# Fetching 12 of 20 units' sampling positions by DMA in a deformable-attention and mixture-of-experts kernel

## The chip, the cores and the metric

The kernel runs on all 8 cores of one Trainium2 chip. Each core takes 8 of the 64 batch elements and never talks to the others. The time of a run is the device time of the slowest core, in microseconds (us), and the time of a kernel is the median over its runs. One execution is taken by the hardware profiler. Its views show the slowest core, core 4 here.

Engines: PE is TensorE (PEld its weight loads), DVE is VectorE, ACT is ScalarE, POOL is GpSimd, SP is SyncE, which here only issues DMAs.

## The reference, cut to what matters

```
xn  = layernorm(x)                          # x: 64 x 256 x 256
K, V = ctx @ Wk.T + bk, ctx @ Wv.T + bv     # ctx: 64 x 120 x 256, 16 heads of 16
Qp  = xn @ Wq.T + bq
off = Qp @ Woff.T + boff                    # 16 heads x 5 points for each query
pos = mod(ref + off + loc, len - 1);  ix = (pos * 120/119) - 0.5
i0  = floor(ix);  w1 = ix - i0;  w0 = 1 - w1      # linear interpolation, zero outside
sk, sv = 0.5 * (w0 * K[i0] + w1 * K[i0+1]), the same for V
attn = softmax(Qp/4 . sk over the 5 points);  ctx = sum(attn * sv)
x = x + ctx @ Wo.T + bo
x = x + sum over the best 2 of 8 experts of router weight * (layernorm(x) @ We[e].T + be[e])
```

## The kernel before, in words

**Gathering without an index.** The interpolated gather is a product of matrices. The keys and values of a batch are turned into differences of neighbouring rows (`dkv`, 128 rows, L935), and a sampled row is the sum of these differences weighted by clip(ix + 1 - row, 0, 1), one weight for each of the 128 rows. So for each query the kernel needs, on 128 partitions, its position less the row number, clamped to 0..1.

**Units.** A batch has 16 heads x 5 points = 80 (head, point) pairs, worked on four heads at a time: 20 units, each a tile of 128 partitions x 1024 columns (4 heads x 256 queries). For each unit:

- *spread* (PE, L1286): four matmuls take the position rows (`pos`, held as three bf16 parts, 3 x 40 rows and a row of ones) to 128 partitions of PSUM, with the row number subtracted by the table `spread`. Two tiles `spread_ps` of two PSUM banks each take turns, so spread u waits for the reader of u - 2.
- *clamp*: either by DVE in one instruction (`unit`, L856) or by ACT in two, `relu` (L685, from PSUM to SBUF) and `cap` (L692, in place). DVE takes the units of `EARLY_DIRECT` (10 of 20) in batches 0 and 1, and those of `DIRECT` (7 of 20) in the others. The result lies in one of `CB = 4` buffers `clip`.
- *gather* (PE, L1302): four matmuls with 32 output rows each. Two units share the one bank `gather_ps`. ACT copies a full pair to `gathered` (*gather_out*, L699), and the next pair may begin then.
- POOL multiplies a pair by the queries (*times_q*, L624).

**The rest of a batch.** Ahead of its units: layernorm of x, a transpose, the offsets (L1389), the arithmetic of the positions on DVE and ACT (L895 to L928; `ix` is written at L728) and their split into `ix_hi`, `ix_mid`, `ix_lo`. SP copies the three parts into `pos` (`positions`, L528). Also the keys and values (L1396) and the queries (L1412). Behind its units: scores (L1339), softmax on DVE and ACT, the split weights copied into `pr_part` by three DMAs (`head_weights`), ten pairs of attention weights times values (L1323, L985), their sums on POOL (L633), the projection (L1353), then the mixture of experts: layernorm, transpose, router (L1430), gates, and 8 expert jobs (L1454, L1459) whose products DVE (L1107) and ACT (L787) weigh. The jobs go through one bank `expert_ps` while there is gathering left, so that each waits for the reader of the last; for the last three batches three more banks, free by then, are used (`free_ps`).

**Order.** Every engine has its own queue of instructions, and semaphores link them. The order on each is written by hand through a table: `PLAN` gives each stage a moment in units of a batch (20 to a batch, so that batch n's stage lies at 20 n + moment), `DIFFER` changes it for single batches, and each engine walks `MOMENTS` and issues what is due. Batches overlap: while batch n is gathered, batch n - 1 is at its softmax, n - 2 at its values and n - 3 at its experts. SP's DMAs (loads, positions, head weights, stores) are ordered by the same table.

**Setup.** SP issues all loads on its one queue (L505). DVE, PE and ACT then build the statics: `wpos` (Wq times Woff, L1468), `lens` and `base`, the split of Wq (L1137), `dbias`, the split of the expert weights (L1170, L652, L800). PE's first instructions wait for all of `pos_w_loads`, among them the small loads of `bq_sb`, `boff_sb` and `mask_sb`. DVE's statics stand at fixed moments (`SETUP_POSITIONS` and others).

## Time and profile before

| | us |
|---|---|
| median of 3 runs | 477.39 (476.36 to 479.58) |
| the profiled execution | 477.05 |
| its span on core 4, first to last instruction | 475.2 |
| span of the other cores | 467.9 to 473.8 |

The execution's own time is its span and 1.85 us around it. The windows used below are cut by what the kernel does: 0 to 34 us is setup (the first gather starts at 34.65), 34 to 122 the gathering of batches 0 and 1 with little behind it, 122 to 373 the stretch in which gathering, attention and experts overlap, and 373 to 475 the end.

### The profile page before, as it was taken

Reading aid. Unit: us, or ns where it says so; the run is one execution under the profiler, and the core shown is the slowest. Engines: PE = TensorE matmul, PEld = TensorE weight load, DVE = VectorE, ACT = ScalarE, POOL = GpSimd, SP = SyncE. Lnnn points to the kernel's source line nnn. Section 1 sums busy time; section 2 is a strip of 40 time slices with the busy share of each in tenths; the row PEclk is TensorE's granted clock in tenths of the full one; section 3 lists DMA queues with packets and bytes.
Section 4 is the critical chain, followed back from the end, with each engine's and each line's share of the span. In section 5 each row is a group of like instructions: output and inputs, shape, how many; then the busy total and the mean of one; then the engine's idle time right before and its main releaser. Section 6 shows DMA issues by size and latency. Waiting matters only on the chain.

```text
span 475.2 us, 11035 instructions; the slowest of 8 cores (467.9 to 475.2 us)
## 1 busy us (share of the span) xinstructions
PE 398.7 (84%) x3440; PEld 253.5 (53%) x3440; DVE 334.3 (70%) x663; ACT 294.8 (62%) x427; POOL 265.4 (56%) x229
## 2 busy tenths in 40 slices
PE   1567879889778969989998899989988998789785
PEld 1344446445345536556566567545655564556553
DVE  1576865975976856778875968687566758879743
ACT  0349799988699548767859596958684782201110
POOL 2116664556846654559736946687368638327223
PEclk9989899999899989999999999999999999997988
DMA  7940010010020000200120002000200000010000
GB/s 179 329 126 1 5 41 2 19 59 1 8 72 0 2 2 16 61 3 1 34 67 1 3 6 63 2 2 3 63 3 24 8 26 3 7 48 23 2 22 22
DMA packets 16029, 16.16 MB, mean 34 GB/s; under 512 B 5230, under 2 KB 14862, under 8 KB 15718
## 3 DMA queue, kind: packets, MB, share of 16 engines
q1 hardware_dynamic: 15974, 15.47, 11.0%
q8 instruction: 29, 0.48, 0.4%
q14 instruction: 26, 0.21, 0.1%
HBM read 11.40 MB, written 2.10 MB: 28 GB/s over the span
## 4 chain that ended last, share of the span: by engine, by line
PE 50%; issue 17%; DVE 16%; ACT 10%; POOL 2%; DMA 2%; SPq 1%; DVEq 1%; ACTq 0%; POOLq 0%
PE expert_ps L1459 10%; PE gather_ps L1302 10%; PE spread_ps L1286 10%; ACT clip L685 4%; PE spread_ps L1459 4%; PE misc L1353 3%; DVE clip L856 3%; PE misc L1396 3%; ACT clip L692 3%; DVE prod_v L985 2%; PE misc L1412 2%; PE expert_ps L1454 2%; PE misc L1323 2%; PE misc L1339 2%; DMA bq_il_sb<-in_bq_il 2%
## 5 line engine op out<-in xcount | busy, mean ns | idle before, releaser
L624 POOL TENSOR_TENSOR prod_k<-gathered,q_il 128x512 f32<-128x512 f32 x80 | 105.8, 1329 | 77.6 <-ACT gathered L699 53.5
L685 ACT ACTIVATE clip<-spread_ps 128x1024 f32<-128x1024 f32 x98 | 100.7, 1027 | 32.8 <-PE spread_ps L1286 32.2
L1286 PE MATMUL spread_ps<-pos,spread 128*128 128x256 bf16 x640 | 96.1, 276 | 17.4 <-DVE clip L856 12.6
L692 ACT ACTIVATE clip<-clip 128x1024 f32<-128x1024 f32 x98 | 104.4, 1065 | 3.2
L1302 PE MATMUL gather_ps<-clip,dkv 128*32 128x256 f32 x1280 | 89.1, 393 | 8.4 <-ACT clip L692 5.6
L633 POOL TENSOR_TENSOR sum_v<-sum_v,prod_v 128x512 f32<-128x512 f32 x56 | 73.3, 1318 | 40.8 <-DVE prod_v L985 40.5
L856 DVE TENSOR_SCALAR clip<-spread_ps 128x1024 f32<-128x1024 f32 x62 | 75.2, 1212 | 19.8 <-PE spread_ps L1286 19.8
L1286 PEld LDWEIGHTS spread_ps<-pos,spread 128*128 128x128 bf16 x640 | 54.8, 99 | 61.7 <-issue 55.0
L699 ACT COPY gathered<-gather_ps 128x512 f32<-128x512 f32 x80 | 46.9, 586 | 28.5 <-PE gather_ps L1302 28.2
L1302 PEld LDWEIGHTS gather_ps<-clip,dkv 128*32 128x32 f32 x1280 | 34.5, 110 | 41.7 <-issue 29.5
L1459 PE MATMUL expert_ps<-we_hi,mx_lo 128*128 128x512 f32 x92 | 46.8, 509 | 0.0
L985 DVE TENSOR_TENSOR prod_v<-misc,gathered 128x512 f32<-128x512 f32 x56 | 38.2, 682 | 10.5 <-PE misc L1323 10.3
L1107 DVE SCALAR_TENSOR_TENSOR acc<-expert_ps,gate,acc 128x256 f32<-128x256 f32 x59 | 28.4, 482 | 21.5 <-PE expert_ps L1459 17.5
L1459 PE MATMUL expert_ps<-we_lo,mx_hi 128*128 128x512 f32 x92 | 37.7, 410 | 0.0
L1459 PE MATMUL expert_ps<-we_hi,mx_hi 128*128 128x512 f32 x92 | 37.6, 409 | 0.0
L1323 PE MATMUL misc<-pr_part,weigh 128*128 128x256 bf16 x140 | 27.5, 279 | 9.3 <-DVE prod_v L985 6.2
L641 POOL TENSOR_TENSOR stream<-stream,part 128x512 f32<-128x512 f32 x16 | 20.6, 1289 | 24.5 <-ACT part L787 24.1
L1323 PEld LDWEIGHTS misc<-pr_part,weigh 128*128 128x128 bf16 x140 | 11.5, 100 | 21.5 <-issue 19.9
L1454 PE MATMUL expert_ps<-be_rows,pick 96*128 96x512 bf16 x46 | 18.3, 397 | 4.1 <-DVE acc L1107 2.5
L1339 PE MATMUL misc<-prod_k,cons 128*32 128x160 f32 x512 | 21.5, 303 | 0.0
L768 ACT COPY mx_t<-expert_ps 128x512 f32<-128x512 f32 x8 | 4.8, 595 | 26.9 <-PE expert_ps L1423 26.9
L1353 PE MATMUL misc<-wo_sb,sum_v 128*128 128x256 f32 x64 | 17.5, 404 | 4.6 <-DVE sum_v L1000 4.6
(141 smaller groups left out, 662.0 us busy)
## 6 DMA issues: line engine op xcount, KB each, us to landing
x_sb<-in_x SPq DMA_DIRECT2D x8, 256.0 KB, 3.1
gathered<-in_we SPq DMA_DIRECT2D x1, 2048.0 KB, 16.0
stream<-in_x SPq DMA_DIRECT2D x8, 256.0 KB, 2.8
out<-stream SPq DMA_DIRECT2D x8, 256.0 KB, 2.2
spread<-in_spread SPq DMA_DIRECT2D x1, 1280.0 KB, 9.3
ctx_sb<-in_ctx SPq DMA_DIRECT2D x8, 120.0 KB, 3.0
pr_part<-pr_parts SPq DMA_DIRECT2D x24, 40.0 KB, 1.9
wkv_sb<-in_wkv SPq DMA_DIRECT2D x1, 512.0 KB, 6.8
```

Source lines behind the costliest of these rows:

```text
L624: nc.gpsimd.tensor_tensor(prod_k[:, u:u + 2, :], gathered[b.par][:, u:u + 2, :], q, ALU.mult).then_inc(prod_k_done, 1)
L633: nc.gpsimd.tensor_tensor(s, s, prod_v[:, (m - HP) % VB, :], ALU.add).then_inc(sum_v_done[m % HP], 1)
L685: nc.scalar.activation(clip[:, u % CB, :], spread_ps[u % 2][:, :], ACT.Relu, bias=1.0, scale=-1.0).then_inc(relu_done, 1)
L692: nc.scalar.activation(c, c, ACT.Relu, bias=1.0, scale=-1.0).then_inc(cap_done, 1)
L699: nc.scalar.copy(flat(gathered[b.par][:, u:u + 2, :]), gather_ps[:, :]).then_inc(gathered_done, 1)
L856: nc.vector.tensor_scalar(clip[:, u % CB, :], spread_ps[u % 2][:, :], 0.0, 1.0, ALU.max, ALU.min).then_inc(direct_done, 1)
L985: nc.vector.tensor_tensor(into, weights_ps(b, m), flat(gathered[b.par][:, 2 * m:2 * m + 2, :]), ALU.mult).then_inc(prod_v_done, 1)
L1286: mm = nc.tensor.matmul(spread_ps[u % 2][:, j * Q:(j + 1) * Q], spread[:, h % HALF * NK + k, :], pos[b.par][:, h // HALF, :], start=True, ...
L1302: mm = nc.tensor.matmul(gather_ps[32 * j:32 * j + 32, u % 2 * Q:(u % 2 + 1) * Q], dkv[b.par][:, 32 * h:32 * h + 32], clip[:, u % CB, j * Q ...
L1323: mm = nc.tensor.matmul(weights_ps(b, m)[:, u % 2 * Q:(u % 2 + 1) * Q], weigh[:, u % HG, :], pr_part[:, :, u // HG, :], start=True, stop=True)
L1353: mm = nc.tensor.matmul(misc[0][:, t * D:(t + 1) * D], sum_v[:, p, t * P:(t + 1) * P], wo_sb[:, p, :], start=(p == 0), stop=(p == HP - 1))
L1459: mm = nc.tensor.matmul(job_ps(b, j), xs[:, d, t * P:(t + 1) * P], ws[:, d, EJ * c * OUT_D:EJ * (c + 1) * OUT_D], start=False, stop=(n == ...
```

## The change

- **Positions by DMA.** Eight units of a batch (`DIRECT` = 1, 4, 6, 9, 11, 14, 16, 19, in every batch) keep the way over PE: spread, then one DVE instruction (`bound`). The twelve others (`RAMPED`) have no spread. SP stores 48 rows of `ix` to DRAM (`store_ix`), and for each ramped unit fetches one contiguous row of 4 KB to all 128 partitions (`fetch`, a source with step 0): 512 KB written for each of 96 units. ACT's `relu` then reads SBUF in place, with the row number as bias, and `cap` follows as before.
- **Rows permuted.** The 80 position rows are reordered, so that those of the direct units come first and each ramped unit's four lie together. Woff's columns are reordered on the chip by 22 small POOL copies (`rows_done`), and boff's by 11 small DMAs. `pos` has one half instead of two, filled by one DMA instead of three; `spread` has 32 tables instead of 40.
- **Buffers.** `clip` becomes `clip_d` (2) and `clip_r` (6). One tile `spread_ps` instead of two; the freed banks make two `gather_ps` and two `expert_ps`, used in turn.
- **Loads and statics.** Mask, biases and router loads (16 DMAs) go to ACT's queue, Woff and Wq come ahead of the constants, `tables` behind the expert weights, and `cons` is split. The statics of setup are given moments in the table like any stage. `pows` and `epsilon` are set by memset. `be_sb` moves to other memory.
- **Orders.** `PLAN` and `DIFFER` are new throughout, with an entry for each of the batches 0 to 7.

```diff
+DIRECT = (1, 4, 6, 9, 11, 14, 16, 19)
+RAMPED = tuple(u for u in range(UNITS) if u not in DIRECT)
-CB = 4
+CD = 2
+CR = 6
-    "spread": tuple(range(0, 20)), "relu": tuple(range(0, 20)), "ramp": tuple(range(0, 20)),
-    "cap": tuple(u + 0.75 for u in range(0, 20)),
+    "spread": (1, 3.5, 5.25, 11, 14, 16, 18, 18.5), "bound": (2.25, 3.75, 6.5, 11, 12.75, 15.25, 16, 17.25),
+    "fetch": (-16, -14.5, -13.75, -11, -10.5, -1.25, -0.5, -0.5, 1.25, 2.25, 4.25, 4.5),
+    "relu": (-2.25, 0, 0.75, 2.25, 7.25, 9, 9.25, 10, 10.5, 11.25, 16.25, 18.25),
+    "cap": (0.25, 2.25, 5.5, 5.75, 7.75, 9.75, 9.75, 11.5, 15.25, 15.5, 16.75, 18.75),
...
-        spread_ps = [ps(f"spread_ps{i}", GH * Q) for i in range(2)]
-        gather_ps = ps("gather_ps", 2 * Q)
-        expert_ps = ps("expert_ps", EJ * OUT_D)
+        spread_ps = ps("spread_ps", GH * Q)
+        gather_ps = [ps(f"gather_ps{i}", 2 * Q) for i in range(2)]
+        expert_ps = [ps(f"expert_ps{i}", EJ * OUT_D) for i in range(2)]
...
             load_x(Batch(0))
+            load([(woff_sb, woff), (wq_sb, wq)], wq_loaded)
             load(norm_loads, norm_loaded)
             load(pos_w_loads, pos_w_loaded)
             load_ctx(Batch(0))
             load(kv_w_loads, kv_w_loaded)
-            load(tables_loads, tables_loaded)
+            load([(flat(spread[:, :, :]), spread_d.bitcast(BF16))], spread_loaded)
+            load([(wq_il_sb, wq_il)], wq_il_loaded)
             load_x(Batch(1))
             load_ctx(Batch(1))
+            load(moe_loads, moe_loaded)
             load([(we_sb, we)], we_loaded)
-            load(moe_loads, moe_loaded)
+            load(tables_loads, tables_loaded)
...
+                sp.dma_start(pos[b.par][0:3 * DROWS, :], ix_parts[0:DROWS, :, :]).then_inc(pos_loaded[b.par], 16)
+            def store_ix(b):
+                sp.wait_ge(ix_done, b.n + 1)
+                if b.has(2):
+                    sp.wait_ge(gather_full, UNITS * (b.n - 1))
+                sp.dma_start(bass.AP(units_ix.tensor, b.par * NR * GH * Q, [[Q, NR * GH], [1, Q]]), ix[DROWS:POS, :]
+                             ).then_inc(ix_stored[b.par], 16)
+            def fetch(b, u):
+                if u == RAMPED[0]:
+                    sp.wait_ge(ix_stored[b.par], 16 * (b.pair + 1))
+                clip_free(sp, b, u)
+                sp.dma_start(clip_of(b, u), bass.AP(units_ix.tensor, (b.par * NR + (ROW_UNITS.index(u) - ND)) * GH * Q, [[0, P], [1, GH * Q]])
+                             ).then_inc(fetched[place(b, u) % CR], 16)
...
+            for g, k, step, count in RUNS:
+                given = woff_sb.rearrange("p (c h j k l) -> p c h j k l", c=DC, h=2, j=GH, l=2)[:, :, g % 2, :, :, g // 2]
+                for c in range(DC):
+                    into = woff_rows[:, c * POS + first:c * POS + first + GH * count].rearrange("p (k j) -> p k j", j=GH)
+                    nc.gpsimd.tensor_copy(into, given[:, c, :, k:k + step * (count - 1) + 1:step].rearrange("p j k -> p k j")
+                                          ).then_inc(rows_done, 1)
...
             def relu(b, u):
-                act.wait_ge(spread_full, UNITS * b.n + u + 1)
-                if b.has(1) or u >= CB:
-                    act.wait_ge(gather_full, UNITS * b.n + u + 1 - CB)
-                nc.scalar.activation(clip[:, u % CB, :], spread_ps[u % 2][:, :], ACT.Relu, bias=1.0, scale=-1.0
+                act.wait_ge(fetched[place(b, u) % CR], 16 * (place(b, u) // CR + 1))
+                nc.scalar.activation(clip_of(b, u), clip_of(b, u), ACT.Relu, bias=rowc(R_RAMP), scale=-1.0
                                      ).then_inc(relu_done, 1)
...
+            def bound(b, u):
+                dve.wait_ge(spread_full, place(b, u) + 1)
+                clip_free(dve, b, u)
+                nc.vector.tensor_scalar(clip_of(b, u), spread_ps[:, :], 0.0, 1.0, ALU.max, ALU.min).then_inc(bound_done, 1)
...
             def spread_out(b, u):
-                if b.has(1) or u >= 2:
...
+                if place(b, u):
+                    pe.wait_ge(bound_done, place(b, u))
...
             def gather(b, u):
-                if u % 2 == 0 and (b.has(1) or u >= 2):
-                    pe.wait_ge(gathered_done, UNITS // 2 * b.n + u // 2)
+                if u % 2 == 0 and pair >= 2:
+                    pe.wait_ge(gathered_done, pair - 1)
```

`clip_free` makes the writer of a clip buffer wait for the gather that read its last contents: two direct units back for `clip_d`, six ramped units back for `clip_r`.

## Rows read from the trace of the kernel before

**Rows 1.** The page: busy time of each engine, then the chain that ended last, by engine.
```profile
PE 398.7 (84%) x3440; PEld 253.5 (53%) x3440; DVE 334.3 (70%) x663; ACT 294.8 (62%) x427; POOL 265.4 (56%) x229
...
PE 50%; issue 17%; DVE 16%; ACT 10%; POOL 2%; DMA 2%; SPq 1%; DVEq 1%; ACTq 0%; POOLq 0%
```

**Rows 2.** Windows by stage: busy us and instructions of each engine, clock, DMA share, GB/s.
```profile
core 4: us, PE busy (x) PEld busy (x) DVE busy (x) ACT busy (x) POOL busy (x), PEclk, DMA share, GB/s
0.00:34.00 34.00, 14.42 (x59) 10.61 (x60) 15.47 (x46) 7.71 (x13) 5.03 (x14) 0.95 0.77 221
34.00:122.00 88.00, 73.13 (x799) 41.63 (x797) 62.87 (x85) 76.54 (x105) 54.41 (x41) 0.97 0.06 18
122.00:373.00 251.00, 227.51 (x2087) 145.36 (x2087) 184.01 (x371) 183.75 (x263) 158.73 (x136) 0.98 0.07 21
373.00:475.00 102.00, 83.66 (x500) 55.94 (x497) 71.94 (x164) 26.81 (x47) 47.26 (x40) 0.92 0.06 19
```

**Rows 3.** Windows of line 1286 alone (the spread matmuls), the same stages.
```profile
34.00:122.00 88.00, 29.15 (x200) 17.11 (x200) 0.97 0.06 18
122.00:373.00 251.00, 59.90 (x394) 33.55 (x394) 0.98 0.07 21
373.00:475.00 102.00, 5.02 (x36) 2.92 (x34) 0.92 0.06 19
```

**Rows 4.** Groups of instructions by line: busy us, mean ns of one, idle before them, releasers.
```profile
L692 ACT ACTIVATE clip<-clip 128x1024 f32<-128x1024 f32 x98 | 104.4, 1065 | 3.2
L685 ACT ACTIVATE clip<-spread_ps 128x1024 f32<-128x1024 f32 x98 | 100.7, 1027 | 32.8 <-PE spread_ps L1286 32.2 <-issue 0.2
L856 DVE TENSOR_SCALAR clip<-spread_ps 128x1024 f32<-128x1024 f32 x62 | 75.2, 1212 | 19.8 <-PE spread_ps L1286 19.8
...
L574 POOL COPY pows<-cons 128x1 f32<-128x1 f32 x2 | 0.4, 183 | 3.8 <-DMA cons<-in_cons 3.8
```

**Rows 5.** Waits from 122 to 373 us: total us, times, longest.
```profile
ACT clip L685 <- PE spread_ps L1286: 27.6, 21, 3.1
...
ACT gathered L699 <- PE gather_ps L1302: 19.9, 13, 3.7
...
DVE acc L1107 <- PE expert_ps L1459: 8.8, 9, 1.8
...
PE spread_ps L1286 <- DVE clip L856: 7.5, 7, 3.6
```

**Rows 6.** DMA issues: count, KB of each, median us from issue to landing.
```profile
x_sb<-in_x SPq DMA_DIRECT2D x8, 256.0 KB, 3.1
gathered<-in_we SPq DMA_DIRECT2D x1, 2048.0 KB, 16.0
...
wkv_sb<-in_wkv SPq DMA_DIRECT2D x1, 512.0 KB, 6.8
...
prod_k<-in_be SPq DMA_DIRECT2D x1, 192.0 KB, 13.9
```

**Rows 7.** Windows, 12 to 24 us alone, while the loads run (columns as in rows 2).
```profile
12.00:24.00 12.00, 6.87 (x25) 4.59 (x24) 6.43 (x21) 4.23 (x7) 1.27 (x1) 1.00 1.03 330
```

**Rows 8.** Timeline of setup: start us, duration us, engine, line, what.
```profile
10.46 1.96 PE L1468 MATMUL misc<-prod_k 128*128 128x80 f32 x8 [10.46 <-DMA mask_sb<-in_mask_t]
...
15.32 0.45 SPq L505 DMA_DIRECT2D prod_k<-in_be  x1
...
22.87 0.48 DVE L918 SCALAR_TENSOR_TENSOR z<-below,lens,rest 80x256 f32<-80x256 f32 x1
...
23.44 0.60 ACT L728 ACTIVATE below<-z,cons 80x256 f32<-80x256 f32 x1 [0.48 <-DVE z L918]
...
34.65 1.07 PE L1302 MATMUL gather_ps<-clip,dkv 128*32 128x256 f32 x16
```

**Rows 9.** Timeline near 123 us: one DVE instruction while POOL works.
```profile
123.36 1.32 POOL L598 TENSOR_TENSOR stream<-stream,bo_sb 128x512 f32<-128x512 f32 x1
123.65 1.31 DVE L918 SCALAR_TENSOR_TENSOR z<-below,lens,rest 80x256 f32<-80x256 f32 x1
```

**Rows 10.** Timeline of ACT: its last copy of a gathered pair.
```profile
395.04 0.58 ACT L699 COPY gathered<-gather_ps 128x512 f32<-128x512 f32 x1 [2.36 <-PE gather_ps L1302]
```

More of the change, by code:

```diff
@@ L62 @@
 BIAS_ROWS = 96
-C_ID, C_DIFF, C_SCORE = 0, P, 2 * P
-C_ROW = C_SCORE + 2 * REP * 32
-C_IOTA = C_ROW + 8
-C_ALL = C_IOTA + NE
-R_SCALE, R_SHIFT, R_ONE, R_LESS, R_POW, R_EPS = range(6)
-S_LOC, S_ONES = 0, Q
-S_ALL = S_ONES + P
-def direct(b):
-    return EARLY_DIRECT if b.n < len(STARTING) else DIRECT
-def by_act(b):
-    return [u for u in range(UNITS) if u not in direct(b)]
+C_ID, C_DIFF, C_ROW = 0, P, 2 * P
+C_SCORE = C_ROW + 16
+C_ALL = C_SCORE + 2 * REP * 32
+R_SCALE, R_SHIFT, R_ONE, R_LESS, R_POW, R_EPS, R_RAMP = range(7)
+S_LOC, S_ALL = 0, Q
 def constants():
@@ new lines @@
+        "spread": (-4.25, 0.25, 4.75, 5.75, 11.25, 12.5, 15.75, 19.25),
+        "bound": (0.25, 1.5, 8.25, 9.5, 12.5, 12.75, 15.25, 16.25),
+        "fetch": (-27, -18.75, -15.5, -13.5, -11.5, -11.25, -8.5, -2.5, -1, -0.5, 1.5, 1.5),
+        "relu": (-2, 0.5, 1.75, 4, 5.75, 6, 7, 8.25, 11, 15, 15, 18.75),
+        "cap": (0.25, 0.5, 3.5, 4.75, 6.5, 10.25, 11, 11.75, 14.75, 15.75, 16.5, 20),
+        "gather": (2.75, 3.5, 3.75, 6, 9.5, 12.25, 13.5, 13.5, 18.75, 21),
+        "gather_out": (3, 5.25, 6.5, 7.75, 15, 15.5, 16, 17.5, 21.25, 23.25),
@@ new lines, in place, with clip_of, clip_free @@
+        def place(b, u):
+            return ND * b.n + DIRECT.index(u) if u in DIRECT else NR * b.n + RAMPED.index(u)
+        def clip_of(b, u):
+            return clip_d[:, place(b, u) % CD, :] if u in DIRECT else clip_r[:, place(b, u) % CR, :]
+        def clip_free(eng, b, u):
+            kind, buffers = (DIRECT, CD) if u in DIRECT else (RAMPED, CR)
+            if place(b, u) >= buffers:
+                before, which = divmod(place(b, u) - buffers, len(kind))
+                eng.wait_ge(gather_full, UNITS * before + kind[which] + 1)
@@ L468, in job_ps, with job_bank, last_job @@
+        def job_bank(b, j):
+            return j % (len(expert_ps) if gathers(b) else len(job_banks))
         def job_ps(b, j):
-            at = 0 if gathers(b) else j % (1 + len(free_ps))
-            return expert_ps[:, :] if at == 0 else free_ps[at - 1]
+            return job_banks[job_bank(b, j)]
+        def last_job(b, bank):
+            return max(j for j in range(JOBS) if job_bank(b, j) == bank)
         def job_out(eng, b, j):
@@ L1444, in expert @@
                         pe.wait_ge(we_lo_done, WE_PIECES)
[L1445 to L1453 removed]
+                bank = job_bank(b, j)
+                earlier = [i for i in range(j) if job_bank(b, i) == bank]
+                if earlier:
+                    job_out(pe, b, earlier[-1])
+                elif bank >= len(expert_ps) and gathers(Batch(b.n - 1)):
+                    pe.wait_ge(bound_done, ND * B)
+                elif bank and b.has(1):
+                    job_out(pe, Batch(b.n - 1), last_job(Batch(b.n - 1), bank))
                 nc.tensor.matmul(job_ps(b, j), pick[:, c, :], be_rows[:, :], start=True, stop=False)
```

598 lines of the change are left out of this document (371 added, 227 removed).

## The prediction

> **What bounds the kernel now.** I read the page first, for the busy shares and the chain that ended last: TensorE is busy 84% of the span and is half of the chain, twice as much as VectorE and ScalarE together [rows 1]. Shares over the whole span mix stages, so the windows by stage come next [rows 2]. The reader is to see four different kernels in them. In setup (0 to 34 us) no engine is full and the DMA engines are. From 34 to 122 us ScalarE is the fullest, 76.5 of 88 us (87%), with TensorE at 73.1 (83%). From 122 to 373 us TensorE has 227.5 of 251 us (91%), while VectorE and ScalarE stand at 184 each (73%) and GpSimd at 159 (63%). At the end (373 to 475 us) TensorE has 82% and VectorE 71%, and ScalarE is nearly out of work. The waits of the long stage say the same from the other side: ScalarE's `relu` waited 27.6 us for spread matmuls and its copies 19.9 us for gathers, while TensorE waited only 7.5 us for VectorE's clamps [rows 5]. Everyone waits for TensorE there.
>
> **What the change removes.** The spread matmuls alone take 29.2, 59.9 and 5.0 us of TensorE in the three stages [rows 3]; 12 of 20 units lose them, so TensorE loses 0.6 of that: 17.5, 35.9 and 3.0 us, 56 in all. In the long stage it falls to 191.6 us.
>
> **What ScalarE and VectorE get.** A ramped unit costs ScalarE 1.027 + 1.065 = 2.09 us, a direct one costs VectorE 1.21 us [rows 4]. After the change `relu` reads SBUF; the row nearest to that is `cap`, SBUF to SBUF, so I take 1.065 for both, 0.04 more for each of 96. By batch: in batches 0 and 1 ScalarE goes from 10 units to 12 (4 units more in all, 8.4 us, and 1 us for the slower read), VectorE from 10 to 8 (4.8 us less in all). From batch 2 on ScalarE goes from 13 units to 12 and VectorE from 7 to 8. In the long stage, some 5 batches, ScalarE has 183.8 - 5 x 2.09 + 60 x 0.04 = 175.7 us, VectorE 184.0 + 5 x 1.21 = 190.1. So TensorE (191.6) and VectorE (190.1) are level, and ScalarE is close. What TensorE gives up can be used only as far as these two follow. VectorE can't be packed as tightly as its busy time says: the same instruction of line 918 took 0.48 us with GpSimd idle and 1.31 us beside a GpSimd instruction [rows 8, 9], and a shorter stage puts the same GpSimd work beside less time.
>
> **The long stage.** If 191.6 us of TensorE were packed at its old 91%, the stage would take 211 us; if the two level engines reach only 78%, 245. I take 86%, near what ScalarE reached from 34 to 122 us as the fullest engine (87%), since the buffers help: two `gather_ps` let the next pair start before the copy of the last, two `expert_ps` remove most of VectorE's 8.8 us of waits for expert products [rows 5], and six `clip_r` let ScalarE work ahead. 191.6 / 0.86 = 223; the second expert bank I put at -2: 221 us, 30 less.
>
> **34 to 122 us.** ScalarE was the fullest, and gets 9.4 us more of it for batches 0 and 1, against units that can be clamped as early as their positions land. 86 us at 92% would be 93, but VectorE and TensorE (73.1 - 17.5 = 55.6 us) have room, and experts' work can move up. Bounds 84 (nothing of ScalarE's growth is felt and 4 us of its waits go) and 97; I take 91, 3 more.
>
> **The end.** 102 us with 3.0 us of spreads gone and one more pair of banks in use for batches 5 and earlier; the last three batches had four banks before as well. The last copy of a pair is at 395 us [rows 10], and the 80 us behind it hold attention, projection and experts of the last batches, whose steps this change only reorders. Bounds 92 and 104; I take 98.
>
> **Setup.** TensorE's first instruction waited for `mask_sb` until 10.46 us [rows 8]. Mask and biases now come over ScalarE's queue (16 issues of some 0.45 us each, by SP's row; ScalarE had nothing to do until 12.5 us, so these cost nothing). In their place stand the 22 GpSimd copies of `woff_rows`: at the 0.183 us of the nearest copy [rows 4] 4.0 us, at twice that 8, behind Woff and Wq at about 6 us, so TensorE starts at 10 to 14 us. Against it, VectorE's statics no longer stand behind the split of Wq. `ix` of batch 0 was ready at 24.0 us [rows 8]; now 21 to 26. It must then go to DRAM and back over SP's queue, which still holds expert weights and tables: `be_sb` was issued at 15.3 and took 13.9 us to land, that is at 29.2 [rows 6, 8], and nearly the same bytes are to be moved. A first fetch lands at 31 to 34 us, `relu` and `cap` take 2.1, and the first gather starts at 34 to 37 instead of 34.65. I take 1 us more: 35. The positions by SP's other parts cost less than before, one DMA in place of three.
>
> **The DMAs.** 96 fetches of 512 KB are 50 MB beside 15.5 now. While the loads ran, all queues moved 330 GB/s [rows 7]: 1.6 us for a fetch, 19 us for a batch whose period will be some 44. That is hidden, and 3.1 us to land for 256 KB [rows 6] plus 0.8 for the other half is less than the 20 us that six buffers give. The other bound is 131 GB/s, of the expert weights (2048 KB in 16.0 us), or 4.0 us for each [rows 6]; it is not hidden, and is the second rival below. I take a value near the first, as the rows of a fetch are 4 KB long and contiguous like the weights' that ran in that window. SP's time is no bound: 12 issues of 0.45 us for a batch. But SP waits in order: a fetch that waits for its buffer holds back `positions`, `head_weights`, loads and stores queued behind it, and for those ScalarE, TensorE and VectorE wait in turn.
>
> The Trainium skill (DMA: Bandwidth & Descriptors, section "Latency and other measured facts") has a row that speaks against my value: copies whose streams walk HBM in lock step at large powers of two fell to 103 GB/s from over 200, an effect of sharing memory channels as it infers. Sixteen DMA engines reading the same 4 KB at the same time could be a case of it. By its 103 GB/s a fetch would be an estimated 5.1 us. No row of this trace has a source with step 0, so none shows it.
>
> **Sum.** 35 + 91 + 221 + 98 = 445 us of span, and 1.85 around it: 447. The profiled execution is 0.3 us under the median of the runs, so both stand at 477 to within the spread. TensorE would then be busy 341 of 445 us (77%). Its clock was granted at 0.92 to 0.98 of 2.4 GHz in stages where it was busy 82 to 91% [rows 2], and at 83% it still had 0.97, so I add nothing for the clock.
>
> **Rivals.**
> *Better packing.* VectorE and TensorE reach 91% in the long stage (211 us, less 2) and the end takes 94: 35 + 88 + 209 + 94 + 2 = 428. For: TensorE reached 91% with one bank fewer. Against: it was alone at the limit, now two are. Chance 0.15.
> *The freed time isn't used.* Units still leave at the pace of ScalarE, whose 2.1 us for each ramped unit and copies stand in one order with everything else, and of GpSimd behind it. The long stage keeps 247 us, the others as forecast: 473, at the edge of no change (within 1% is about what a measurement of this kernel can tell from none). For: ScalarE's waits for spreads were only 27.6 us. Against: those waits are just what goes. Chance 0.11.
> *Fetches set the pace (slower).* Fetches run at the 131 GB/s of the row above, one after another: 96 x 4.0 = 384 us from 33 on, 4 us for the last unit's clamp and gather, and the 80 us that lay behind the last gather: 33 + 384 + 4 + 80 + 2 = 503. The point from which it decides: the last gather is at 395 now, so a fetch above (395 - 37) / 96 = 3.7 us loses. For: eight cores fetch at once, each row is read 128 times, and one queue holds all. Against: 330 GB/s was moved with all eight cores loading. The skill's 103 GB/s is the same rival at a higher price. Chance 0.14.
> That a step of the change does nothing isn't likely: the matmuls are counted.
>
> **Chances and range.** Forecast 0.60, better packing 0.15, no use 0.11, slower 0.14. Faster by over 1%: 0.60 + 0.15 + 0.02 of the third; within 1%: 0.09; slower: 0.14. The bounds of the stages around the forecast give 430 to 470; the range takes in most of the second and third case and leaves out the fetches: 427 to 473.
>
> **What would show it.** Line 1286 with 256 matmuls instead of 640, and TensorE busy near 341 us. Spread waits of ScalarE gone, with waits for DMAs `units_ix` in their place under 10 us in all; fetches landing in 3 to 5 us at a DMA share near 0.4 in the long stage. The three busiest engines within a few per cent of each other there. VectorE's mean per instruction slightly up. The first gather at 34 to 37 us. Wrong would be: landings above 8 us and ScalarE's `relu` waiting for them in every batch (third rival), or a last gather still near 390 us with ScalarE or GpSimd over 85% (second).

## The result, and the profile after

The changed kernel took 446.14 us (median of 4 runs, 441.01 to 473.5) beside 478.49 us for the kernel before in the same comparison: a ratio of 0.9278 [0.9194, 0.9362], faster. The forecast was 447 us. A second comparison on another chip gave 448.05 against 477.28, 0.9365 [0.9331, 0.94]. Some executions are slower, most of them with a lower granted clock on one die (the 473.5 us above); the medians include them, but the ratios and the differences between kernels below don't. The execution shown below took 444.39 us; its slowest core, core 7, spans 442.8.

The page after, to read beside [rows 1]: busy time, the chain that ended last, and the DMA queue of SP with its bytes and its share.

```profile
PE 355.8 (80%) x3056; PEld 222.1 (50%) x3056; DVE 318.2 (72%) x664; ACT 294.4 (66%) x423; POOL 266.9 (60%) x249
...
q1 hardware_dynamic: 28383, 65.26, 48.3%
...
PE 47%; issue 16%; DVE 15%; ACT 12%; DMA 5%; ACTq 2%; DVEq 1%; POOLq 0%; SPq 0%; POOL 0%
```

TensorE issued 384 matmuls fewer and lost 43 us of busy time. DMA has risen from 2 to 5% of the chain, and the page puts 3 of these 5 down to one load, `bq_sb`.

Windows by stage, cut at the same work as [rows 2]: the kernel before had copied 24 gathered pairs by 122 us and 74 by 373, this one by 136 and 354.5. Columns as in rows 2.

```profile
0.00:49.00 49.00, 17.46 (x67) 11.30 (x69) 14.44 (x45) 8.78 (x15) 7.39 (x34) 0.99 0.60 177
49.00:136.00 87.00, 63.23 (x672) 31.58 (x676) 52.86 (x84) 82.29 (x107) 52.70 (x41) 0.85 0.68 206
136.00:354.50 218.50, 203.42 (x1894) 129.78 (x1885) 185.72 (x379) 183.69 (x265) 161.99 (x137) 0.99 0.56 171
354.50:443.00 88.50, 71.72 (x436) 49.42 (x434) 65.20 (x159) 19.59 (x38) 44.83 (x39) 0.93 0.07 23
```

The stages are 49, 87, 218.5 and 88.3 us long; forecast were 35, 91, 221 and 98. The long stage is 32.5 us shorter than before and the end 14, and setup is 15 us longer. So the total is right because a miss of 14 us in setup meets misses of 4, 2.5 and 10 the other way. The 14 us are those of the slowest core: the first gather starts at 38.3 to 49.0 us on the eight cores (43.3 in the mean), and started at 32.8 to 34.9 (34.1) in the kernel before.

Line 1473 alone, the spread matmuls, in the middle stages, to read beside [rows 3]:

```profile
49.00:136.00 87.00, 13.18 (x76) 6.67 (x76) 0.85 0.68 206
136.00:354.50 218.50, 24.87 (x163) 13.98 (x164) 0.99 0.56 171
```

Groups of instructions, after: the ramped units' `relu` and `cap`, VectorE's clamp, the spread matmuls, and two DMA issues.

```profile
L867 ACT ACTIVATE clip_r<-clip_r,cons 128x1024 f32<-128x1024 f32 x96 | 109.3, 1152 | 7.6 <-DMA clip_r<-units_ix 7.6
L873 ACT ACTIVATE clip_r<-clip_r 128x1024 f32<-128x1024 f32 x96 | 100.2, 1061 | 0.9 <-ACT clip_r L867 0.4
L1039 DVE TENSOR_SCALAR clip_d<-spread_ps 128x1024 f32<-128x1024 f32 x64 | 77.8, 1216 | 25.1 <-PE spread_ps L1473 24.4
...
L1473 PE MATMUL spread_ps<-pos,spread 128*128 128x256 bf16 x256 | 40.8, 284 | 7.8 <-DVE clip_d L1039 7.3
...
clip_r<-units_ix SPq DMA_DIRECT2D x96, 512.0 KB, 5.1
gathered<-in_we SPq DMA_DIRECT2D x1, 2048.0 KB, 19.3
```

ScalarE's waits for spreads (27.6 us in the long stage before, [rows 5]) are gone; what took their place, over the whole span, is 7.6 us of waits for fetches. A fetch lands 5.1 us after its issue.

Where setup went, from the timeline of core 7 (start us, duration us, engine, line, what; in brackets the idle time before it and its releaser), to read beside [rows 8]:

```profile
1.78 8.54 ACTq L855 DMA_DIRECT2D boff_sb<-in_boff_col  x11
...
7.26 2.90 POOL L743 COPY prod_k<-prod_k 128x8 f32<-128x8 f32 x22 [6.06 <-DMA prod_k<-in_wq]
...
10.31 1.96 PE L1662 MATMUL misc<-prod_k 128*128 128x80 f32 x8 [10.31 <-POOL prod_k L743]
10.35 0.41 ACTq L859 DMA_DIRECT2D bq_sb<-in_bq_col  x1
...
23.74 0.67 PE L1667 MATMUL misc<-bq_sb,prod_k 128*80 128x1 f32 x4 [11.47 <-DMA bq_sb<-in_bq_col]
...
24.72 0.15 DVE L1314 TENSOR_TENSOR bpos<-misc,boff_sb 80x1 f32<-80x1 f32 x1 [11.54 <-PE misc L1667]
...
35.51 0.60 ACT L912 ACTIVATE below<-z,cons 80x256 f32<-80x256 f32 x1 [1.57 <-DVE z L1102]
...
48.98 1.08 PE L1492 MATMUL gather_ps<-clip_r,dkv 128*32 128x256 f32 x8 [1.31 <-ACT clip_r L873]
```

The 22 copies were quick (2.9 us), and TensorE's first product started as before. Then it waited 11.5 us for `bq_sb`: 1 KB, issued on ScalarE's queue behind the eleven parts of `boff_sb`, which took that queue 8.5 us to issue. Issued at 10.35 us, while weights, tables and the 2 MB of experts' weights were in flight from SP's queue, it landed only 13.3 us later. The three small loads behind it on that queue (1 KB and twice 8 KB) took 11.9 to 13.6 us as well. Positions need `bq_sb`, so `ix` was done at 36.1 us instead of 24.0, and the first gather came at 49 instead of 34.65. On cores 0, 1, 3, 4 and 6 of the same execution `bq_sb` was issued by 9.0 us and landed near 16; on 2, 5 and 7, issued at 10.4 to 12, it landed at 22 to 24.

That load is not all of the delay. On the five cores where it landed near 16 us the biases of the positions (`bpos`) were done about as early as before (16.6 to 17.8 us, before 14.4 to 16.7), but `ix` only at 28.0 to 29.2 and the first gather at 38.3 to 43.4. From `bpos` to `ix` core 0 took 11.4 us, where 8.0 had been enough. Its timeline shows what came in between: ScalarE's table load of 1.28 us, which used to run at 12.5 us before anything waited for it, now stands at 18.5 in front of the copy of x's transpose, and VectorE splits Wq and takes the statistics of x (24.3 to 27.2 us) between two steps of the positions.

The last copy of a pair ([rows 10] before) is 28 us earlier, and 76 us lie behind it where 80 did:

```profile
366.63 0.59 ACT L883 COPY gathered<-gather_ps 128x512 f32<-128x512 f32 x1 [0.61 <-PE gather_ps L1492]
```

### The profile page after: what moved, and what is told of

Same layout as the page of the kernel before. It is cut to its first block, busy times and chain, and to the rows that moved or that the text cites. A ratio compares the mean times of both kernels' runs of the same rounds, so it can differ in the third digit from the quotient of the medians.

```text
span 442.8 us, 10320 instructions; the slowest of 8 cores (430.2 to 442.8 us)
## 1 busy us (share of the span) xinstructions
PE 355.8 (80%) x3056; PEld 222.1 (50%) x3056; DVE 318.2 (72%) x664; ACT 294.4 (66%) x423; POOL 266.9 (60%) x249
## 3 DMA queue, kind: packets, MB, share of 16 engines
q1 hardware_dynamic: 28383, 65.26, 48.3%
## 4 chain that ended last, share of the span: by engine, by line
PE 47%; issue 16%; DVE 15%; ACT 12%; DMA 5%; ACTq 2%; DVEq 1%; POOLq 0%; SPq 0%; POOL 0%
PE expert_ps L1653 12%; PE gather_ps L1492 11%; ACT clip_r L867 4%; PE spread_ps L1473 4%; PE misc L1532 4%; ACT clip_r L873 3%; PE misc L1514 3%; DMA bq_sb<-in_bq_col 3%; DVE prod_v L1172 3%; DVE clip_d L1039 2%; PE expert_ps L1648 2%; PE spread_ps L1653 2%; ACTq L855 2%; DMA clip_r<-units_ix 2%; ACT gathered L883 2%
## 5 line engine op out<-in xcount | busy, mean ns | idle before, releaser
L867 ACT ACTIVATE clip_r<-clip_r,cons 128x1024 f32<-128x1024 f32 x96 | 109.3, 1152 | 7.6 <-DMA clip_r<-units_ix 7.6
L873 ACT ACTIVATE clip_r<-clip_r 128x1024 f32<-128x1024 f32 x96 | 100.2, 1061 | 0.9 <-ACT clip_r L867 0.4
L1039 DVE TENSOR_SCALAR clip_d<-spread_ps 128x1024 f32<-128x1024 f32 x64 | 77.8, 1216 | 25.1 <-PE spread_ps L1473 24.4
L1492 PE MATMUL gather_ps<-clip_r,dkv 128*32 128x256 f32 x768 | 62.7, 413 | 11.3 <-ACT clip_r L873 10.5
L1653 PE MATMUL expert_ps<-we_hi,mx_lo 128*128 128x512 f32 x104 | 52.5, 505 | 0.0
L1492 PE MATMUL gather_ps<-clip_d,dkv 128*32 128x256 f32 x512 | 42.9, 406 | 8.6 <-DVE clip_d L1039 5.4
L1473 PE MATMUL spread_ps<-pos,spread 128*128 128x256 bf16 x256 | 40.8, 284 | 7.8 <-DVE clip_d L1039 7.3
L1172 DVE TENSOR_TENSOR prod_v<-misc,gathered 128x512 f32<-128x512 f32 x56 | 38.3, 684 | 10.7 <-PE misc L1514 10.4
L1492 PEld LDWEIGHTS gather_ps<-clip_r,dkv 128*32 128x32 f32 x768 | 21.9, 114 | 35.7 <-issue 28.6
L1296 DVE SCALAR_TENSOR_TENSOR acc<-expert_ps,gate,acc 128x256 f32<-128x256 f32 x68 | 32.5, 480 | 8.2 <-PE expert_ps L1653 3.8
L1473 PEld LDWEIGHTS spread_ps<-pos,spread 128*128 128x128 bf16 x256 | 22.0, 100 | 28.6 <-issue 25.2
L1492 PEld LDWEIGHTS gather_ps<-clip_d,dkv 128*32 128x32 f32 x512 | 14.6, 113 | 24.1 <-issue 19.1
L1514 PEld LDWEIGHTS misc<-pr_part,weigh 128*128 128x128 bf16 x140 | 9.9, 100 | 27.6 <-issue 26.7
```

Source lines behind the costliest of these rows:

```text
L867: nc.scalar.activation(clip_of(b, u), clip_of(b, u), ACT.Relu, bias=rowc(R_RAMP), scale=-1.0).then_inc(relu_done, 1)
L873: nc.scalar.activation(clip_of(b, u), clip_of(b, u), ACT.Relu, bias=1.0, scale=-1.0).then_inc(cap_done, 1)
L1039: nc.vector.tensor_scalar(clip_of(b, u), spread_ps[:, :], 0.0, 1.0, ALU.max, ALU.min).then_inc(bound_done, 1)
L1172: nc.vector.tensor_tensor(into, weights_ps(b, m), flat(gathered[b.par][:, 2 * m:2 * m + 2, :]), ALU.mult).then_inc(prod_v_done, 1)
L1296: nc.vector.scalar_tensor_tensor(acc[:, t, :], product, gate[:, t, e:e + 1], acc[:, t, :], ALU.mult, ALU.add).then_inc(expert_done, 1)
L1473: mm = nc.tensor.matmul(spread_ps[:, j * Q:(j + 1) * Q], spread[:, GH * ROW_UNITS.index(u) + j, :], pos[b.par][:, :], start=True, stop=True)
```

## The experiments

Ratios are to the kernel before, timed on the same chip in the same comparison. The first four ran together (before: 477.28 us).

**after_again**, the changed kernel once more:

> The changed kernel as it is, as the yardstick for the runs beside it: 441 to 448 us, about 0.93 of the kernel before on the same chip, first gather at 45 to 49 us on the slowest core.

Measured: 448.05 us, 0.9365 [0.9331, 0.94], and a first gather at 48.2 us on the slowest core, core 0. This is the partner of the next three.

**bq_first**, the late load moved ahead:

```diff
...
+            act.dma_start(bq_sb[:, :], bq_col).then_inc(bq_loaded, 16)
...
-            act.dma_start(bq_sb[:, :], bq_col).then_inc(bq_loaded, 16)
```

> Theory: TensorE's second group of setup matmuls waits for the query bias, whose DMA is issued on ScalarE's queue behind 11 small bias DMAs at 10.4 us and lands at 23.7; all statics of the positions stand behind it. With the bias issued second on that queue it lands before 5 us, the first gather comes 7 to 10 us earlier (39 to 42 instead of 49), and the time falls by as much as the slowest core's delay, 4 to 9 us. Rival 1: the 11 small DMAs themselves are as late (VectorE's first static waits for them too), the wait only changes its name, and nothing is gained. Rival 2: ScalarE's order in the first two batches or the fetches behind the expert weights absorb an earlier start, and the time stays within 1%.

Measured: 442.55 us, 0.928 [0.9249, 0.9311], 4 us under after_again by the ratios. `bq_sb` is no longer waited for. On core 7 (timeline) the biases of the positions come at 15.33 us instead of 24.72 and the first gather at 38.05 instead of 48.98:

```profile
15.33 0.15 DVE L1314 TENSOR_TENSOR bpos<-misc,boff_sb 80x1 f32<-80x1 f32 x1 [2.30 <-DMA boff_sb<-in_boff_col]
...
38.05 1.08 PE L1492 MATMUL gather_ps<-clip_r,dkv 128*32 128x256 f32 x8 [1.37 <-ACT clip_r L873]
```

On cores 0, 3 and 5 the eleven issues are themselves late now: VectorE waits there for `boff_sb` until 21 to 22 us, and the first gather is at 45 to 46. So the theory held on five cores and the first rival on three, and the mean first gather moved only from 43.7 us (after_again) to 41.9. On core 7, where it moved most against after_again (49.08 to 38.05), 5.6 of 11.0 us are left at the last copy (362.97 against 368.58).

**spread_as_before**, the spread matmuls repeated two or three times for each direct unit, so that 640 run again, and all else as changed:

```diff
-                for j in range(GH):
+                for j in [j for _ in range(3 - place(b, u) % 2) for j in range(GH)]:
```

> Each direct unit's spread matmuls are done two or three times into the same place, so TensorE does 640 of them as before the change, with no new wait. Theory (the gain is TensorE's 384 matmuls fewer): TensorE is over 90% busy in the long stage already, so 38 us of matmuls between 136 and 354 us come back onto it, and the time rises by 25 to 40 us, to 470 to 485. Rival (the gain comes from orders and buffers): TensorE has 87 us of idle time, the additional matmuls go into it, and the time rises by under 10 us.

Measured: 472.34 us, 0.9879 [0.9844, 0.9913]: by the ratios 24.5 us more than after_again, of 30.3 that the change brought on this chip, and at the low end of what the theory gave. The group and the long stage of its profile:

```profile
L1473 PE MATMUL spread_ps<-pos,spread 128*128 128x256 bf16 x640 | 85.1, 282 | 8.4 <-DVE clip_d L1039 6.6
```
```profile
136.00:380.00 244.00, 233.96 (x2228) 157.47 (x2219) 192.41 (x391) 189.87 (x271) 166.33 (x141) 1.00 0.53 157
```

TensorE is at 96% of that stage: 30.5 us more of it in a stage about 25 us longer. Without the removed matmuls most of the gain is gone: with as many of them as before, all else in the change leaves 1.2%. That doesn't make the rest of the change worthless, as the next run shows.

**gather_wait_last**, the second gather bank without its use. For 45 of 79 pairs, those whose copy stands ahead of the next pair's gathers in the order, TensorE waits for the last pair's copy:

```diff
-                if u % 2 == 0 and pair >= 2:
+                if u % 2 == 0 and pair >= 1 and moment_of("gather_out", pair - 1) <= moment_of("gather", pair):
+                    pe.wait_ge(gathered_done, pair)
+                elif u % 2 == 0 and pair >= 2:
```

> For 45 of 79 pairs of units TensorE waits for the copy of the last pair before it gathers the next, as with one gather bank (the other 34 would lock the written order). Theory (the second bank is part of the gain): each such wait shows 0.6 to 1.2 us of TensorE time when it is the fullest engine, 45 x 0.8 = 36 us at most, of which I expect a third to appear: 8 to 15 us more. Rival (the second bank only makes the order possible): under 4 us more.

Measured: 463.84 us, 0.9714 [0.9692, 0.9735], by the ratios 16.7 us more than after_again, above every figure given. The waits for a bank, in this kernel and then in after_again (total us, times, longest):

```profile
PE gather_ps L1500 <- ACT gathered L889: 29.5, 21, 4.2
```
```profile
PE gather_ps L1492 <- ACT gathered L883: 5.2, 5, 2.0
```

24.3 us more of this wait cost 16.7 us of time. With the 24.5 us of the run before, this is more than the whole gain of 30.3: the two parts don't add up, each needs the other. The new orders, the second `expert_ps` and the six `clip_r` weren't tried alone.

The next four ran together (before: 478.56 us).

**host_rows**, `bq_sb` early, and the two statics of positions permuted by the host, so that neither the 22 copies nor the eleven parts are left:

```diff
-            load([(woff_sb, woff), (wq_sb, wq)], wq_loaded)
+            load([(woff_rows, woff), (wq_sb, wq)], wq_loaded)
...
-                act.dma_start(boff_sb[first:first + GH * count, :],
...
+            act.dma_start(boff_sb[:, :], boff_col).then_inc(boff_loaded, 16)
...
-        return w.reshape(2, ROWS, -1).transpose(1, 0, 2).reshape(POS, -1)
+        return w[[NK * (GH * (u % HG) + j) + u // HG for u in ROW_UNITS for j in range(GH)]]
```

> Woff and boff come from the host already in the new order of rows (as other weights do), so GpSimd's 22 copies and 10 of the 11 small bias DMAs go; the query bias is issued early too. Theory (setup is held up by the small loads): both biases land by 5 to 8 us on every core, VectorE's first static moves from 15 to 23 us to about 11 to 12, the first gather to 35 to 38 us on all cores, and the time is 5 to 9 us under the yardstick's 448, 2 to 4 under that of the run with the query bias alone. Rival (the fetches of batch 0 then stand behind the expert weights and tables on SP's queue until 32 us): the first gather stays at 38 or later and nothing more is gained.

Measured: 441.58 us, 0.923 [0.9199, 0.926], the fastest version of the study, 6 us under after_again by the ratios (on another chip). The biases of positions are done at 9.6 to 12.4 us on all cores, `ix` at 21.5 to 23.7, and the first gather starts at 35.3 to 39.5 (37.6 in the mean), where the forecast for the changed kernel had 34 to 37. The mean span of the eight cores was 438.6 us in after_again, 435.9 in bq_first and 434.4 here. `relu`'s waits for fetches grew to 16.9 us:

```profile
L853 ACT ACTIVATE clip_r<-clip_r,cons 128x1024 f32<-128x1024 f32 x96 | 109.3, 1149 | 16.9 <-DMA clip_r<-units_ix 16.9
```

**host_rows_we_act**, the 2 MB of experts' weights moved to ScalarE's queue as well:

```diff
-            load([(we_sb, we)], we_loaded)
...
+            act.dma_start(we_sb, we).then_inc(we_loaded, 16)
```

> The same, and the 2 MB of expert weights are loaded over ScalarE's queue behind the small loads, so they share the DMA engines with SP's queue instead of standing in it. Theory (a queue is served in order, two queues in turns): the first fetches land in about 4 us and the first gather moves another 2 to 4 us ahead of that kernel's. Rival: the DMA engines are full either way and the weights now come in the way of tables and constants: no change, or up to 3 us later.

Measured: 448.71 us, 0.939 [0.935, 0.9429], 7.7 us more than host_rows by the ratios. Median landing times of three loads, in host_rows and then here:

```profile
gathered<-in_we SPq DMA_DIRECT2D x1, 2048.0 KB, 16.6
spread<-in_spread SPq DMA_DIRECT2D x1, 1024.0 KB, 11.8
```
```profile
gathered<-in_we ACTq DMA_DIRECT2D x1, 2048.0 KB, 18.7
spread<-in_spread SPq DMA_DIRECT2D x1, 1024.0 KB, 19.6
```

A second queue brought no second bandwidth: it let the experts' weights, not needed yet, overtake what was. `spread` and `wq_il` took 8 and 7 us longer to land, and were issued 1.3 and 2.5 us later, as SP's issues grew longer too (0.62 us for `spread`, here 1.76). The first gather was at 40 to 45 us. The Trainium skill says so (DMA: Bandwidth & Descriptors, "Issuing engines are not separate DMA queues"): DMAs started by different engines end up on the same 16 DMA engines and interleave there. The rows agree.

**fetch_distinct**, where the changed kernel's fetches read 128 different rows of 4 KB instead of one row 128 times (the positions of ramped units are left out):

```diff
-                sp.dma_start(clip_of(b, u), bass.AP(units_ix.tensor, (b.par * NR + (ROW_UNITS.index(u) - ND)) * GH * Q, [[0, P], [1, GH * Q]])
+                sp.dma_start(clip_of(b, u), we[:, (ROW_UNITS.index(u) % 4) * GH * Q:(ROW_UNITS.index(u) % 4 + 1) * GH * Q]
```

> Each fetch reads 128 different rows of 4 KB (of the expert weights) instead of the same row 128 times, as many bytes to the same places; the positions of the 12 ramped units are left out by this. Rival (one row read by all DMA engines is slow, 131 GB/s or less): landings fall from 5.1 us well below 4 and DMA share from 48% to 40% or less. Theory (a source with step 0 costs nothing, the landing time is that of a filled queue): landings 4.8 to 5.6 us, share 46 to 50%, time within 1% of the yardstick's 448.

Measured: 448.71 us, 0.9376 [0.9334, 0.9417], beside 0.9365 for the changed kernel. The landing and the queue's share, against 5.1 us and 48.3% in the changed kernel's first profile and 5.7 us and 52.3% in after_again:

```profile
q1 hardware_dynamic: 28383, 65.26, 49.5%
...
clip_r<-in_we SPq DMA_DIRECT2D x96, 512.0 KB, 5.2
```

Reading one row 128 times costs nothing that shows.

**pool_little**, one execution, with two changes in the changed kernel: GpSimd multiplies 4 of 256 columns in its products of line 796 from batch 1 on (most of these scores are left out), and `relu` has a constant bias (the row numbers are left out).

```diff
-                nc.gpsimd.tensor_tensor(prod_k[:, u:u + 2, :], gathered[b.par][:, u:u + 2, :], q, ALU.mult
+                n = 4 if b.n else Q
+                nc.gpsimd.tensor_tensor(prod_k[:, u:u + 2, 0:n], gathered[b.par][:, u:u + 2, 0:n], q[:, :, 0:n], ALU.mult
...
-                nc.scalar.activation(clip_of(b, u), clip_of(b, u), ACT.Relu, bias=rowc(R_RAMP), scale=-1.0
+                nc.scalar.activation(clip_of(b, u), clip_of(b, u), ACT.Relu, bias=1.0, scale=-1.0
```

> From batch 1 on GpSimd multiplies 4 of 256 columns of each pair by the queries, and relu's bias is a constant: this leaves out most of the products with the queries and the row numbers. Theory (VectorE's instructions are stretched while GpSimd works, and the new orders keep the two apart better): VectorE's busy time falls from 318 to 295 to 308 us with the same instructions, most in those of the positions (line 1089 from 698 ns to under 600). Rival (the 16 us that VectorE lost in the change come from elsewhere): it stays within 5 us of 318. Of relu's 1152 ns where 1065 was forecast: with a constant bias it falls to 1060 to 1075 if the bias read is the cause, else it stays.

Measured: 442.37 us, once. Two rows of its groups:

```profile
L868 ACT ACTIVATE clip_r<-clip_r 128x1024 f32<-128x1024 f32 x96 | 100.2, 1058 | 5.8 <-DMA clip_r<-units_ix 5.8
```
```profile
L1058 DVE TENSOR_SCALAR xn<-x_sb,moments,rstd 128x256 f32<-128x256 f32 x16 | 7.6, 516 | 8.2 <-POOL rstd L753 8.2
```

The same `xn` took 756 ns in after_again. VectorE was busy 309.1 us against 318 to 320 in the changed kernel, short of the 295 to 308 expected and outside the rival's 5 us; its line 1089 (`rest`) fell from 698 to 596 ns. From the first gather to the last copy it is 312.6 us in the mean over the cores, against 317.7 and 320.5 in the two profiles of the changed kernel. One execution, and two edits at once: the sizes of the instructions are shown, the gain in time isn't.

The last four ran together (before: 476.83 us), all on host_rows.

**early_positions**, VectorE's positions of batch 0 ahead of the split of Wq, and two fetches issued ahead of the direct units' positions:

```diff
-        "setup_keep": -30, "setup_positions": -17, "setup_positions_out": -16, "setup_queries": -13, "setup_queries_hi": -13,
+        "setup_keep": -30, "setup_positions": -17, "setup_positions_out": -16, "setup_queries": -7, "setup_queries_hi": -8,
...
-        "position_below": -12.25, "position": -10.25, "position_hi": -9.5, "position_rest": -4.75,
+        "position_below": -13, "position_wrap": -12.5, "position": -10.25, "position_hi": -9.5, "position_rest": -4.75,
...
-        "store_ix": -52.5, "positions": -41.75,
+        "store_ix": -52.5, "positions": -18,
```

> host_rows, and for batch 0 VectorE finishes the positions before it splits Wq (which waits for a load until 20 us), and SP issues two fetches ahead of the positions' own DMA. Theory (the order on VectorE and SP is what now holds batch 0 back): ix is written at 17 to 19 us instead of 21 to 22, but the fetches still stand behind the expert weights and tables on SP's queue until about 29 us, so the first gather moves only 1 to 4 us, to 33 to 36, and the time falls by 1 to 3 us from 441.6. Rival: what stands in front is the queue alone: first gather and time unchanged.

Measured: 447.16 us, 0.9354 [0.932, 0.9389], worse than host_rows (0.923), where a gain of 1 to 3 us was expected. `ix` was done 1 to 3 us earlier, at 18.6 to 21.2 us. But on core 1, the slowest, its store of 48 KB, issued at 21.25 us behind the experts' weights and the tables, held SP until the first fetch was issued at 29.6. The 48 KB of `pos`, issued at 30.6 us behind two fetches, landed 9.1 us later, and its first user waited:

```profile
29.63 0.81 SPq L687 DMA_DIRECT2D clip_r<-units_ix  x2
30.63 0.72 SPq L672 DMA_DIRECT2D pos<-ix_parts  x1
...
39.83 1.01 PE L1459 MATMUL spread_ps<-pos,spread 128*128 128x256 bf16 x4 [11.25 <-DMA pos<-ix_parts]
```

The first gather was at 41 to 47 us instead of 35 to 39.

**weights_later**, early_positions with experts' weights and the tables issued behind the third fetch:

```diff
+                    if b.n == 0 and n == 2:
+                        load([(we_sb, we)], we_loaded)
+                        load(tables_loads, tables_loaded)
```

> The same, and the 2 MB of expert weights and the tables are issued after the third fetch of batch 0 instead of before the first. Theory (SP's queue is served in order): the first fetch lands 3 to 5 us after its issue at 21 us, the first gather starts at 28 to 31 us; the weights then come 10 us later, at 38 to 42 us, and VectorE stands at their split for some us, which costs part of it: 436 to 440 us in all. Rival: VectorE's wait for the weights takes all of it or more: 442 to 448.

Measured: 446.03 us, 0.9316 [0.928, 0.9351]: inside the rival's 442 to 448. The store was no longer held up (the first fetch is issued at 20.6 to 23.2 us), but the first fetches took 6.5 to 8.6 us to land where 3 to 5 were expected, `relu` began at 28.2 to 30.8, and TensorE's first spread waited for `pos` until 29.0 to 33.2. The first gather was at 34.9 to 39 us instead of 28 to 31. VectorE's wait for the experts' weights was 3.3 us on the slowest core.

**weights_later_split_later**, that with the split of the experts' weights six units later:

```diff
-        "setup_differences": -6, "setup_biases": 2, "setup_experts": (2, 3.25, 8.25, 12.75),
+        "setup_differences": -6, "setup_biases": 2, "setup_experts": (8, 9.25, 12.25, 14.75),
...
```

> The same with the split of the weights six units later in the order of VectorE, ScalarE and GpSimd, so that nobody waits for them. Theory: first gather at 28 to 31 us and the whole of it kept: 432 to 438 us. Rival (ScalarE is full from the first gather on and batch 0's work only spreads out): 439 to 443.

Measured: 452.83 us over all seven executions, 0.9358 [0.9318, 0.9398] from only two of them (445.57 and 447.38 us): no gain, and on little ground.

**relu_constant**, host_rows with `relu`'s bias a constant (the row numbers are left out), which gives ScalarE 9 us:

```diff
-                nc.scalar.activation(clip_of(b, u), clip_of(b, u), ACT.Relu, bias=rowc(R_RAMP), scale=-1.0
+                nc.scalar.activation(clip_of(b, u), clip_of(b, u), ACT.Relu, bias=1.0, scale=-1.0
```

> host_rows with a constant as relu's bias, which leaves out the row numbers: ScalarE is spared 96 x 0.093 = 9 us. Theory (ScalarE is the fullest engine in the stage of batches 0 and 1 and close to full in the long stage): 3 to 7 us less than host_rows' 441.6. Rival (the stages are set by TensorE and VectorE): under 2 us less.

Measured: 442.92 us, 0.9285 [0.9252, 0.9318], no gain over host_rows. `relu` waited 19.9 us for fetches instead of 16.9. So these 9 us of ScalarE aren't what sets the time after setup. `relu` waits 17 to 22 us for fetches in early_positions, host_rows and this kernel, 12.6 in bq_first, and 7.6 and 9.7 in the two profiles of the changed kernel. Part of it lies ahead of the first gather (5.3 us for the first fetch on host_rows' slowest core). It isn't the early start alone that makes it grow, since early_positions and host_rows_we_act (16.5 us) have it too and start gathering as late as the changed kernel.

## Why the prediction came out

**What carried it.** The reading of the stages was right: TensorE was the limit of the long stage, 12 of 20 units' spread matmuls came off it (59.9 us to 24.9 in that stage, 35.0 for the 35.9 of the sum), and putting their number back took 24.5 of 30.3 us away (spread_as_before). The second gather bank was counted on, and using it for 45 pairs is worth 16.7 us. ScalarE was the limit from 34 to 122 us, as said.

**What came out by luck.** That 447 meets 446 is chance: setup missed by 14 us on the slowest core, and the three other stages by 16 the other way. With setup as forecast and the rest as measured the sum would be 35 + 87 + 218.5 + 88.3 + 1.85 = 431, near the 428 of the rival "better packing". The long stage's 218.5 us for 221 hides two misses as well. TensorE had 203 us of work there for 191.6, and was packed at 93%, not at 86%. That is better than the 91% of the rival. "86%" was meant for TensorE. VectorE's 85% fits its own forecast (190 of 221 us; measured 185.7 of 218.5). ScalarE's 84% doesn't: its sum of 175.7 us meant 80%, and it had 183.7. So TensorE wasn't level with VectorE, and is still the limit.

**The step that failed: setup.** The prediction priced the small loads on ScalarE's queue, "16 issues of some 0.45 us each ... these cost nothing", by ScalarE's idle time. ScalarE did have nothing else to do, but the issues stood ahead of `bq_sb` in its queue: eleven of them took 8.5 us together, and a load of 1 KB issued at 10.35 us took 13.3 us to land. The step listed what ScalarE loses and not what is queued behind the issues. It put `ix` at 21 to 26 us, where it was done at 28.0 to 36.1, and the stage at 35 us, where the slowest core took 49. Some 3 us of that, from the biases to `ix`, are not the loads' but the new order's on ScalarE and VectorE. With the loads' part removed (host_rows) the first gather starts at 35.3 to 39.5 us. The way from `ix` to the first gather, over DRAM, was priced about right: 12.9 us on core 7, where the forecast's 34 to 37 less 21 to 26 leaves 11 to 13. On the eight cores it was 10.3 to 15.0.

How much of the time that was: 4 us by bq_first and 6 by host_rows, by the ratios. In the mean over the cores the first gather moved by 6 us from after_again to host_rows (43.7 to 37.6) and the span by 4.2. So the cost of the delay was near its mean over the cores, not the 14 us of the slowest one. What became of the other 2 us isn't shown; `relu`'s longer waits for fetches, at a DMA share of 0.7 to 0.8 in the first two batches, are a candidate.

**Sizes that were off.**
- TensorE was busy 355.8 us, forecast 341. The spread matmuls fell as counted, but in the long stage TensorE as a whole fell by 24.1 us (227.5 to 203.4), not by their 35. Line by line, its other matmuls rose there by only some 2 us (the gathers from 55.9 to 54.6, not at all). The other 9 us were overlap. Matmuls of neighbouring lines run into each other: in the kernel before, four spreads run from 202.25 to 202.85 us and the next line's matmul starts at 202.69. So a line's own busy time counts stretches that TensorE doesn't get back when the line goes. From the first gather to 136 us the gathers did rise, from 26.8 to 33.3 us, in part by the clock (below).
- `relu` took 1.152 us, forecast 1.065 from `cap`. Its bias is now a column: with a constant it is 1.058 (pool_little). The Trainium skill has this (ScalarE: Activation LUTs, "What ACT_TABLE_LOAD costs"): a pointer operand of one value per partition adds about 93 ns. The rows agree, with 94 ns. In 96 units that is 9 us of ScalarE, and relu_constant shows that they cost no measurable time.
- VectorE's mean per instruction was to rise a little. It fell, from 334.3 us in 663 instructions to 318.2 in 664, though two more clamps of 1.2 us are among them. That VectorE slows beside GpSimd is so: `z` of line 918 (now 1102) takes 0.45 to 0.48 us alone. Of its eight, five ran beside a GpSimd instruction before, at 1.31 to 1.48 us, and two after, at 0.86 and 1.01 (1022 ns in the mean before, 585 after). Other instructions went the other way (`xn` 619 ns before, 755 after, 516 with little work on GpSimd). The total of GpSimd, which I went by, doesn't tell which instructions meet.
- The end was forecast at 98 us and took 88.3. Of the 14 us that it lost, ten lie before the last copy (12 us for 22), where the last batches' pairs are gathered, and four behind it (76 for 80).
- From 34 to 122 us: 91 forecast, 87 measured. ScalarE was fuller than said: 95% of the window, and 41 of 41 us from 59 to 100.
- "I add nothing for the clock." It was granted at 0.85 in the second stage, and half of it (1.2 of 2.4 GHz) from 48 to 59 us, after TensorE had been busy for 17.5 of the first 49 us:

```profile
48.00:59.00 11.00, 5.52 (x48) 1.82 (x48) 9.07 (x17) 9.40 (x12) 3.58 (x5) 0.51 0.75 284
59.00:100.00 41.00, 28.43 (x319) 15.47 (x312) 18.28 (x23) 41.00 (x54) 25.18 (x16) 0.92 0.70 198
```

Eight gathers took 1.08 us in the first window and 0.64 at full clock (at 205.6 us). But TensorE was busy half of that window and 69% of the next, and ScalarE nearly all of both, so the clock need not have cost time there; no run isolated it.

**The fetches.** 1.6 us for each from 330 GB/s was near: 65.26 MB in 48.3% of 442.8 us is 305 GB/s. A landing of 5.1 us and waits of 7.6 us lie at the edge and inside what was given (3 to 5, under 10). The DMA share was above the forecast 0.4: 0.56 in the long stage and 0.68 before it. The third rival, at 131 GB/s, didn't come. The Trainium skill's 103 GB/s for streams in lock step (DMA: Bandwidth & Descriptors, "Latency and other measured facts") doesn't show here either. 5.1 us is by chance the landing that one fetch alone would have at that rate, but several are in flight at once, and it is 5.2 with distinct rows.

**What stays open.** From the first gather to the last copy the cores take 312 to 333 us in the changed kernel and in bq_first, host_rows, host_rows_we_act, fetch_distinct, early_positions, weights_later and relu_constant, and which core is quick changes from run to run. Why weights_later and relu_constant are some 5 us longer there in the mean than host_rows (323.5 and 323.9 us against 318.9), by one profile each, isn't settled. In gather_wait_last it wasn't tried which pairs matter.

## What to carry to other kernels

Count a DMA's issues against what is queued behind them, not against the idle time of the engine that issues them. Put a small load that a chain needs ahead of everything on its queue: with megabytes of other loads in flight, 1 KB took 13 us here. A load that isn't needed yet belongs behind the others on their queue, not on a second queue, where it took their bandwidth. When matmuls are removed, don't take their line's busy time as what TensorE gets back: here 35 us of a line were 24 of the engine. And where a sum of stages comes out right, compare it stage by stage and core by core: here a setup 14 us longer on the slowest core was hidden, and a one-line move of a load won 4 us back.

## What the runs showed of the hardware that wasn't expected

- A 1 KB load landed 13.3 us after its issue at 10.35 us, while SP's queue was loading megabytes (DMA share 0.96 from 10 to 24 us), and 1 and 8 KB loads issued behind it took 11.9 to 13.6; the same load issued second, near 2 us, wasn't waited for at all. 48 KB behind two fetches of 512 KB took 9.1 us, and 3.3 at the median of its eight in the changed kernel.
- Eleven small strided loads held ScalarE's queue for 8.5 us on core 7, 0.50 to 1.34 us each, and for 6.9 to 10.1 us on the eight cores. SP's issues in the same microseconds on core 7 took 0.43 to 1.33.
- A source read 128 times over moved at the rate of distinct rows: 48.3 and 52.3% of the queue in two profiles, 49.5% with distinct rows, for the same bytes.
- Moving 2 MB to the other queue slowed a 1 MB load on the first from 11.8 to 19.6 us.
